# Key chunks and output chunks in turn, three channel-major chunks held twice, and VectorE taking half of the last evictions

**Profile.** How to read it: one execution, slowest core, us unless ns; L and a number is a source line. 1 busy time by engine, 2 the same in 40 slices (tenths; PEclk the granted TensorE clock), 3 DMA queues, 4 the chain that set the end, 5 groups by cost and what they waited for, 6 DMA issues and landing times. The chain is left out here.

```text
span 1295.9 us, 23702 instructions
## 1 busy us (share of the span) xinstructions
PE 1229.7 (95%) x8396; PEld 1137.6 (88%) x8396; DVE 853.2 (66%) x1296; ACT 835.1 (64%) x1139; POOL 613.8 (47%) x284
## 2 busy tenths in 40 slices
PE   3899999999999899999999989999999999999998
PEld 3798989989899798988989889898988979899896
DVE  5875848667585755857758477584857758577461
ACT  5566757677585755857667576665857658576763
POOL 7253544545454354553545435445543645435430
PEclk9899999999999999999999999999999999999999
DMA  8248557485665746657486564856657565573523
GB/s 312 94 147 293 206 173 240 162 293 195 233 214 188 246 164 234 217 188 248 155 282 214 183 218 153 306 201 208 213 182 272 174 233 204 192 254 127 195 98 130
DMA packets 109139, 266.99 MB, mean 206 GB/s; under 512 B 12240, under 2 KB 12240, under 8 KB 109008
## 3 DMA queue, kind: packets, MB, share of 16 engines
q1 hardware_dynamic: 109008, 265.34, 59.7%
HBM read 198.18 MB, written 67.11 MB: 205 GB/s over the span
## 5 line engine op out<-in xcount | busy, mean ns | idle before, releaser
L284 POOL TENSOR_TENSOR xt_lo<-xt_raw,xt_hi 128x1024 fp32r<-128x1024 f32 x128 | 307.1, 2407 | 434.3 <-ACT xt_hi L544 429.4
L290 POOL TENSOR_TENSOR x_lo<-x_raw,x_hi 128x1024 fp32r<-128x1024 f32 x128 | 294.3, 2305 | 200.5 <-ACT x_hi L549 200.4
L739 DVE TENSOR_TENSOR mx<-ps_k,mx 128x512 f32<-128x512 f32 x224 | 153.8, 686 | 191.7 <-ACT e_raw L553 172.0
L544 ACT ACTIVATE xt_hi<-xt_raw 128x1024 fp32r<-128x1024 f32 x128 | 134.3, 1063 | 150.9 <-DMA xt_raw<-in_xt_dram 150.8
L771 DVE TENSOR_TENSOR e_lo<-e_raw,e_hi 128x1024 fp32r<-128x1024 f32 x128 | 209.4, 1641 | 29.1 <-ACT e_raw L562 29.1
L328 PE MATMUL ps_k<-wk_hi,xt_hi 128*128 128x256 f32 x1024 | 213.4, 290 | 4.8 <-DVE wk_lo L725 3.0
L328 PE MATMUL ps_k<-wk_lo,xt_hi 128*128 128x256 f32 x1024 | 206.1, 283 | 0.0
L595 ACT ACTIVATE o_stage<-ps_e,bias 128x512 f32<-128x512 f32 x256 | 165.9, 683 | 61.2 <-PE ps_e L463 61.1
L553 ACT ACTIVATE e_raw<-ps_k 128x512 f32<-128x512 f32 x256 | 141.9, 599 | 65.4 <-PE ps_k L328 63.7
L328 PEld LDWEIGHTS ps_k<-wk_hi,xt_hi 128*128 128x128 f32 x1024 | 166.0, 190 | 17.2 <-issue 7.9
L455 PE MATMUL ps_e<-xt_hi,m_hi 128*128 128x512 f32 x512 | 163.6, 401 | 16.5 <-ACT o_stage L595 15.6
(11 more groups left out here) (81 smaller groups left out, 1890.9 us busy)
## 6 DMA issues: line engine op xcount, KB each, us to landing
xt_raw<-in_xt_dram SPq DMA_DIRECT2D x128, 512.0 KB, 5.1
x_raw<-in_xn_dram SPq DMA_DIRECT2D x128, 512.0 KB, 3.3
out_dram<-o_stage SPq DMA_DIRECT2D x256, 256.0 KB, 4.1
xs<-in_xt_dram SPq DMA_DIRECT2D x240, 256.0 KB, 4.6
w_setup<-in_w_dram SPq DMA_DIRECT2D x2, 256.0 KB, 9.8
wk<-in_w_dram SPq DMA_DIRECT2D x1, 256.0 KB, 9.4
wq_t<-in_w_dram SPq DMA_DIRECT2D x1, 256.0 KB, 9.7
b_col<-in_b_out_dram SPq DMA_DIRECT2D x1, 1.0 KB, 10.2
```

Source lines behind the costliest of these rows:

```text
L284: nc.gpsimd.tensor_tensor(xt_lo[:, s], xt_raw[:, s], xt_hi[:, s].bitcast(F32), ALU.subtract).then_inc(xt_lo_ready, 1)
L290: nc.gpsimd.tensor_tensor(x_lo[:, s], x_raw[:, s], x_hi[:, s, :, 0:C].bitcast(F32), ALU.subtract).then_inc(x_lo_ready, 1)
L739: nc.vector.tensor_tensor(mx[:], ps_k[:, j % 2, h, :], mx[:], ALU.max).then_inc(max_done, 1)
```

**Timings so far.**

- time, median of 3: 1293.5 us (1293.34 to 1297.21)
- profiled execution, its own time: 1297.79 us
- its span: 1295.9 us
- granted TensorE clock, mean: 0.993
- ScalarE (ACT) busy: 835.1 us, 64%
- GpSimd (POOL) busy: 613.8 us, 47%
- DMA, all queues: 266.99 MB, mean 206 GB/s

**Computes.**

```
xg  = groupnorm(x, 32 groups)                  # (16, 4096, 256)
q, k, v = split(xg @ W_qkv)                    # each (16, 4096, 256)
k   = softmax(k over the 4096 pixels)
ctx = einsum('ndk,nek->dek', k, v)             # 256 x 256 for each image
out = ctx applied to q
y   = x + out @ W_out + b_out
```

**Change tried.** Chunk 2 gets a second channel-major buffer too, so that three chunks of the next image can be had before the output begins; the room comes from the fourth slot of `e_hi`, from `u_sb`, which now lies on `m_lo`, and from `ones`. TensorE does `keys` of chunk 2 after the first output chunk, and from the third output chunk on an output chunk and then a key chunk in turn, so that the last output chunk, and not the last key chunk, stands before the next gather. VectorE evicts the second half of the last four output chunks of an image. The orders on ScalarE, VectorE and GpSimd are moved to fit: `exps(b, 3)` and `e_low(b, 3)` are now inside the gather stage, and the keys of chunk 7 are evicted ahead of it. Three pairs of small VectorE operations become one each.

```diff
-DOUBLED = (0, 1)
-EMIT_ORDER = (2, 3, 4, 5, 6, 7, 0, 1)
+DOUBLED = (0, 1, 2)
+EMIT_ORDER = (3, 4, 5, 6, 7, 0, 1, 2)
-E_SLOTS = 4
+E_SLOTS = 3
+XS_AFTER = {0: (4, 8), 2: (8, 12), 3: (12, 16)}
...
-                    if more2 and u < 6:
-                        for q in range(S_SLOTS + 2 * u, S_SLOTS + 2 * u + 2):
+                    if more2 and u in XS_AFTER:
+                        for q in range(*XS_AFTER[u]):
...
 # TensorE, period
-                gather(b, 0)
+                gather_high(b, 0)
+                turn_max(b, 1)
+                if more:
+                    stats_mean(n)
+                gather_low(b, 0)
                 gather_high(b, 1)
-                turn_max(b, 1)
-                if more:
-                    stats_mean(b + 1)
-                gather_low(b, 1)
                 spread_max(b, 1)
...
                 emit_low(b, parity, 0, 1)
+                if more:
+                    keys(n, np_, 2)
                 emit(b, parity, 1)
-                emit(b, parity, 2)
-                for u in range(3, NCH):
+                for u in range(2, NCH):
+                    emit(b, parity, u)
                     if more:
-                        if u == 5:
-                            keys_high(n, np_, 4, 0, TILES)
+                        if u == 3:
                             turn_max(n, 0)
-                            keys_low(n, np_, 4, 0, TILES)
+                        if u < NCH - 1:
+                            keys(n, np_, u + 1)
+                        if u == 3:
                             spread_max(n, 0)
-                        else:
-                            keys(n, np_, u - 1)
-                    emit(b, parity, u)
-                if more:
-                    keys(n, np_, 7)
...
 # ScalarE
             def emit(b, u):
-                for h in range(CB):
+                for h in range(CB if u < HALF else 1):
...
             def period(b, parity, more, more2):
-                keys_out(b, 7, 0)
-                keys_out(b, 7, 1)
-                if more:
-                    for j in DOUBLED:
-                        xt_high(n, np_, j)
+                if more:
+                    xt_high(n, np_, 0)
+                exps(b, 3)
+                if more:
+                    xt_high(n, np_, 1)
+                x_high(b, 4)
+                scales(b)
+                exps(b, 4)
+                if more:
+                    xt_high(n, np_, 2)
+                for j in range(5, NCH):
+                    x_high(b, j)
+                    exps(b, j)
+                if more:
+                    wk_high(n, np_)
                 wvo_scaled(b, parity)
-                for j in range(HALF, NCH):
-                    x_high(b, j)
-                    if j == HALF:
-                        scales(b)
-                    exps(b, j)
-                if more:
-                    wk_high(n, np_)
...
 # VectorE
+            def emit_second(b, u):
+                dve.wait_ge(e_ps, b * (CB * NCH) + (CB * u + 2))
+                q = CB * u + 1
+                dve.wait_ge(stored[q % O_SLOTS], b * (16 * NCH * CB // O_SLOTS) + 16 * (q // O_SLOTS))
+                nc.vector.tensor_scalar(o_stage[:, q % O_SLOTS, :], ps_e[:, 1, :], bias[:, 1:2], None,
+                                        ALU.add).then_inc(o_ready[1], 1)
...
-                bn_halves(8, 10)
+                bn_halves(8, 12)
                 shift(n, 0)
                 key_maxes(n, 4)
-                bn_halves(10, 12)
+                emit_second(b, 4)
                 shift(n, 1)
                 e_low(n, 0)
+                bn_halves(12, 14)
                 shift(n, 2)
                 key_maxes(n, 5)
-                bn_halves(12, 14)
+                emit_second(b, 5)
                 e_low(n, 1)
+                bn_halves(14, 16)
                 shift(n, 3)
-                e_low(n, 2)
                 key_maxes(n, 6)
-                bn_halves(14, 16)
-                e_low(n, 3)
+                emit_second(b, 6)
                 if more2:
                     bn_sum(b + 2)
+                key_maxes(n, 7)
+                e_low(n, 2)
+                emit_second(b, 7)
```

More of the change, by code:

```diff
@@ L78, in build @@
         b_col = sb("b_col", [P, CB])
-        ones = sb("ones", [P, P])
+        neg_half = sb("neg_half", [P, CB])
+        one_col = sb("one_col", [P, 1])
         zero_eye = sb("zero_eye", [P, 3 * P])
@@ L83, in build @@
         grp = sb("grp", [P, P])
-        neg_half = sb("neg_half", [P, CB])
         mx = sb("mx", [P, 2 * C])
         acc = sb("acc", [P, CB, C])
-        u_sb = sb("u_sb", [P, CB, C])
         m_full = acc
         m_hi = sb("m_hi", [P, CB, C], F32R)
+        with nc.sbuf_tensor("u_sb", [P, CB, C], F32) as u_sb:
+            pass
         m_lo = sb("m_lo", [P, CB, C], F32R)
@@ L170, in build @@
         e_ps = sem("e_ps")
-        o_ready = sem("o_ready")
+        o_ready = [sem(f"o_ready{h}") for h in range(CB)]
         def slot(j, parity):
@@ L206, in store @@
             def store(b, u, h):
-                sp.wait_ge(o_ready, b * (CB * NCH) + CB * u + h + 1)
+                sp.wait_ge(o_ready[h], b * NCH + (u + 1))
                 q = CB * u + h
@@ L262, in _ @@
         def _(pool):
-            nc.gpsimd.memset(ones[:], 1.0).then_inc(consts_ready, 1)
+            nc.gpsimd.memset(one_col[:], 1.0).then_inc(consts_ready, 1)
             nc.gpsimd.memset(neg_half[:], -0.5).then_inc(consts_ready, 1)
@@ L306, in period @@
             def period(b, parity, more, more2):
+                n, np_ = b + 1, 1 - parity
                 if more:
-                    for j in DOUBLED:
-                        xt_low(b + 1, 1 - parity, j)
-                x_low(b, 4)
+                    xt_low(n, np_, 0)
+                    xt_low(n, np_, 1)
+                for j in range(HALF, NCH):
+                    x_low(b, j)
+                    if j == HALF and more:
+                        rstd_of(n, np_)
                 if more:
-                    rstd_of(b + 1, 1 - parity)
-                for j in range(5, NCH):
-                    x_low(b, j)
-                if more:
+                    pool.wait_ge(wk_ready, n + 1)
+                    xt_low(n, np_, 2)
                     for j in range(X_SLOTS):
[L317 to L320, removed]
+                        x_low(n, j)
+                    for j in range(3, NCH):
+                        xt_low(n, np_, j)
             images(pool, period)
@@ L394, in gather_high @@
                 if j == HALF and not (isinstance(b, int) and b == 0):
-                    pe.wait_ge(o_ready, b * (CB * NCH))
+                    for ready in o_ready:
+                        pe.wait_ge(ready, b * NCH)
                 pe.wait_ge(x_lo_ready, b * NCH + (j + 1))
@@ L448, in emit_high @@
                 if u > 0:
-                    pe.wait_ge(o_ready, b * (CB * NCH) + (CB * (u - 1) + h + 1))
+                    pe.wait_ge(o_ready[h], b * NCH + u)
                 elif h == 0:
@@ L483, in _ @@
             for d in range(CB):
-                last = nc.tensor.matmul(ps_e[:, 0, 0:C], ones[:], wq_t[:, d, :], start=(d == 0), stop=(d == CB - 1))
+                last = nc.tensor.matmul(ps_e[:, 0, 0:C], one_col[:].broadcast_to([P, P]), wq_t[:, d, :], start=(d == 0), stop=(d == CB - 1))
             last.then_inc(setup_ps, 1)
@@ L494, in period @@
             def period(b, parity, more, more2):
-                gather(b, 0)
-                gather_high(b, 1)
+                n, np_ = b + 1, 1 - parity
+                gather_high(b, 0)
                 turn_max(b, 1)
                 if more:
-                    stats_mean(b + 1)
-                gather_low(b, 1)
+                    stats_mean(n)
+                gather_low(b, 0)
+                gather_high(b, 1)
                 spread_max(b, 1)
                 if more:
-                    stats_var(b + 1)
+                    stats_var(n)
+                gather_low(b, 1)
                 for j in range(2, NCH):
                     gather(b, j)
-                n, np_ = b + 1, 1 - parity
                 if more:
@@ L595, in emit @@
                     nc.scalar.activation(o_stage[:, q % O_SLOTS, :], ps_e[:, h, :], ACT.Identity,
-                                         bias=bias[:, h:h + 1]).then_inc(o_ready, 1)
+                                         bias=bias[:, h:h + 1]).then_inc(o_ready[h], 1)
             for j in range(NCH):
@@ L613, in _ @@
             for j in range(4, NCH):
[L614 to L620, removed]
+                keys_out(0, j, 0)
+                keys_out(0, j, 1)
+                if j >= 5:
+                    exps(0, j - 5)
             def period(b, parity, more, more2):
                 n, np_ = b + 1, 1 - parity
-                keys_out(b, 7, 0)
-                keys_out(b, 7, 1)
                 if more:
-                    for j in DOUBLED:
-                        xt_high(n, np_, j)
-                wvo_scaled(b, parity)
-                for j in range(HALF, NCH):
```

(58 more changed lines are left out.)

**After the run.** Run time went down by 1.7%.

The changed kernel takes 1272.55 us (median of 4, 1272.11 to 1274.44) against 1293.97 us before (median of 4). The ratio is 0.9832, with a 95% interval of 0.9813 to 0.9852: 21.4 us or 1.7% faster. The profiled span is 1270.7 us.

What follows compares the result with a forecast made beforehand. TensorE was taken to bound the kernel, with only its waits to win: 15 + 3 + 7 = 25 us won, less 8 and 4 us of costs, net 13 us, so 1293.5 - 13 = 1280.5 us, given as 1281, range 1263 to 1302 us.

Steps and rivals of the forecast that it cites:

- TensorE bounds, and only its waits can be won: Whole kernel: TensorE is busy 1229.7 of 1295.9 us, no matmul goes, so only its 66.2 us idle can shrink.
- The eviction waits and the xt_lo waits go, with half as much again hidden, 25 us: TensorE's output and key chunks: most of 15.6 and 3.4 us of waits go, plus waits hidden in busy time.
- 15 + 3 us of visible waits and 7 us hidden: TensorE's gain: 15 us eviction waits, 3 us channel-major remainder waits, 7 us in modelled busy time; about 25 us.
- the reasons given for it: Output stage: key chunks between output chunks and VectorE's quarter of evictions cut 15.6 us; chunk 2 held twice cuts 3.4 us.
- VectorE's share of the evictions: Output stage: VectorE takes a quarter of the 256 evictions of 683 ns, helping remove most of 15.6 us.
- three output chunks in a row outran ScalarE: Output stage: a key chunk between nearly all output chunks helps remove most of the 15.6 us waiting for ScalarE's evictions.
- The costs, 8 us in the gather stage and 4 us in the last output chunks: Gather stage: ScalarE's added work costs 0.5 us an image, 8 us; VectorE's added work may delay last output chunks, 4 us.
- the 1.1 us that the forecast went by: Gather stage: the later high parts on ScalarE come about 1.1 us later, taken as 0.5 us for each image.
- The rival, three exponential slots costing 2 us an image: Gather stage: ScalarE falls behind, 32 us against 25 won, 1300.5 us; slower by over 0.3% had chance 0.22.

**Why the prediction was right in direction and too high by 8 us.**

Forecast were 1281 us and a range of 1263 to 1302 us; 1272.55 us was measured, against 1293.97 us before.

**The main cause.** ScalarE works in program order, and before the change the split of a reloaded key chunk stood in that order ahead of the eviction of an output chunk. The load was late, so the eviction was too (150.8 us of ScalarE's time went to waiting for these loads), and TensorE waited for the PSUM half: 15.6 us in 18 stretches that its waits show, each of them just behind such a wait of ScalarE, and some more inside its busy time. With the splits moved behind the evictions, and nothing else changed, the kernel before took 1269.6 us (ratio 0.9827, against 0.9832 for the change), which is the whole gain. The change removes the same wait another way: with the third chunk held twice each reload has one chunk more of time, ScalarE's wait for the loads that this split reads nearly vanishes (9.9 us idle ahead of the split from all causes), and TensorE's wait for evictions is 0.7 us. That it is the third buffer that does this was seen with the buffer alone: ScalarE's wait for these loads was 8.3 us and TensorE waited for no eviction, though that kernel took 1304.3 us for another reason, told below.

**TensorE bounds, and only its waits can be won: right.** It is 96% busy after, with the same 8396 matmuls.

**The eviction waits and the xt_lo waits go, with half as much again hidden, 25 us: right in size, in part by luck.** The forecast was 15 + 3 us of visible waits and 7 us hidden. In the profiled executions the two waits fell by 14.9 and 3.4 us, TensorE's idle time by 19.4 us in all and its busy time by 5.8 us, 25.2 us together; between the medians it is 21.4 us. But the reasons given for it were two that the runs reject and only one that they bear out. VectorE's share of the evictions does nothing: with ScalarE evicting all halves again the changed kernel took 1273.53 us, and VectorE's evictions alone made the kernel before slower, 1304.38 us. That three output chunks in a row outran ScalarE isn't so either: the kernel with only the splits moved keeps them in a row. The prediction took the wait for ScalarE's work where it was ScalarE's wait for a load; the 150.8 us that ScalarE's splits waited for their loads stood in the page. That the 15 us came out all the same, although two of the three means named for it do nothing, is luck.

**The costs, 8 us in the gather stage and 4 us in the last output chunks: this is the step that failed.** TensorE's wait for x_lo rose by 2.0 us and that for the block maxima by 1.4 us, and that for e_lo fell by 2.8 us, so the gather stage cost 0.6 us; the halves that VectorE evicts made TensorE wait 0.3 us. It wasn't for want of work: the split and the two exponentials that ScalarE got there, less two key evictions, are 1.06 + 1.06 + 1.05 - 2 x 0.60 = 2.0 us by the page before, and not the 1.1 us that the forecast went by. Without the 12 us of costs the sum is 1293.5 - 25 = 1268.5 us; the measured 1272.55 us lies 4 us above that and 8 us below the forecast of 1280.5 us.

**The rival, three exponential slots costing 2 us an image: real, but not in this change.** Three slots alone took 1318.84 us, 23 us above the kernel before on that chip, and the third buffer alone, which needs them, 1304.3 us. A large part of the cost wasn't ScalarE falling behind. It was a tiny operation: the two VectorE subtractions (dm) from which ScalarE makes the block scales, ahead of its next exponentials, took up to 2.25 us each where they take 0.22 us, because GpSimd was at a subtraction of its own: with the third buffer alone 28 of the 32 were so long, and each of them ended 0.02 to 0.03 us after one of GpSimd's. ScalarE's wait for them was 43.1 us, against 15.1 us before the change. Merged into one they were held once instead of twice, ScalarE's wait fell to 12.6 us, and the kernel with the third buffer took 1278.52 us instead of 1304.3 us (ratios 0.9891 and 1.0081). The Trainium skill, "SBUF — State Buffer", section "SBUF: two separate sides", says that VectorE and GpSimd share one pair of SBUF ports as an exclusive lock, held for a whole instruction, and that a VectorE operation takes it in a 2-port mode, or with two SBUF inputs against a GpSimd operation that reads SBUF. By that rule both forms of this subtraction can be held, and the traces agree (1754 ns median for the pair's operations, 1739 ns for the merged one, each against about 0.2 us when free). For three slots alone the merge wasn't run, so there the share of the stall is open; ScalarE's wait for dm was 50.3 us in it.

**Why the changed kernel escapes it.** Its order, and not its merge: with the pairs put back it took 1271.35 us, and the subtraction was short (220 to 233 ns) in all 16 images, as no operation of GpSimd overlapped it. It is also early: in the changed kernel ScalarE came to its result 3.8 to 5.6 us after it was there, where with the third buffer alone it stood waiting. Putting only the last key chunk ahead of the last output chunk took the third-buffer kernel from 1304.3 to 1286.87 us (ratios 1.0081 and 0.9938); both subtractions of a pair were then held in 7 images instead of 13, and ScalarE's wait for them fell from 43.1 to 19.2 us. The change also does the step ahead of the subtraction, the turning of the maximum on TensorE, half a gather chunk sooner; that part wasn't run alone, so the division between the two moves is open.

**What else stays open.** Moving the splits also happened to free the subtraction in all images (343 ns at most), and the merge alone won about 5 us on the kernel before (1286.55 against 1291.57 us). So of the 24.8 us that moving the splits won (1269.6 against 1294.38 us) some 5 us may be the stall's and some 20 us the evictions'; no run separates them. Freeing the subtraction isn't enough by itself: with VectorE's evictions alone it was free as well (281 ns at most), and that kernel took 1304.38 us.

**What to carry to other kernels.**

An engine's program is a queue: whatever waits for a DMA should stand behind the work that others wait for, and when a wait names an engine's output, look at what that engine itself waited for just before. A tiny VectorE operation on a critical chain can cost as much as a whole GpSimd operation if the two overlap, so merge such operations or place them in GpSimd's gaps. A buffer that is paid for with another stage's slots moves the wait, unless the order is changed with it.

**What the runs showed of the hardware.**

A VectorE subtraction of 128 x 2 elements took 215 to 2250 ns in one kernel. When two such operations followed each other, GpSimd could start its next operation between them, so that both were held: in the kernel before, one image's pair of the subtractions called dm took 2.92 us, from 694.55 us on, while GpSimd's splits ran until 695.31 us and from 695.25 to 697.44 us (first VectorE, then GpSimd):

```profile
694.55 2.92 DVE L757 TENSOR_SCALAR dm<-m_blk,m_all 128x2 f32<-128x2 f32 x2
```

```profile
690.56 4.75 POOL L284 TENSOR_TENSOR xt_lo<-xt_raw,xt_hi 128x1024 fp32r<-128x1024 f32 x2 [7.41 <-ACT xt_hi L544]
695.25 2.19 POOL L290 TENSOR_TENSOR x_lo<-x_raw,x_hi 128x1024 fp32r<-128x1024 f32 x1
```

The large VectorE subtractions for e_lo, of two SBUF inputs, are held as well, 1641 ns in the mean before and 2128 ns after, where a free one takes 1.2 us. Those that took over 1.4 us are 57 of 128 before and 94 of 128 after; every one of them began while GpSimd was at an operation and ended 1.08 to 1.09 us after that operation's end, so it stood still until GpSimd was through and then did nearly all of its work. TensorE's wait for e_lo was only 0.5 us after the change, so this cost hardly any time.

```profile
L776 DVE TENSOR_TENSOR e_lo<-e_raw,e_hi 128x1024 fp32r<-128x1024 f32 x128 | 272.4, 2128 | 6.6 <-ACT e_raw L567 6.2
```

TensorE's busy time is no floor. With the same 8396 matmuls and the same granted clock of 0.995 it was 1236.5 us with three e_hi slots alone, 1229.7 us with the merge alone and 1223.9 us in the changed kernel.
